# Offsets computed tile by tile, two visits ahead, in one sequence of 16 tile visits over both layers

## The edit

The steps of both layers form one sequence of 16 visits (layer, tile). The offsets of a tile are convolved, turned and copied two visits before its own, its distances and hats follow one visit before; only the first two tiles of layer A are made ahead of the first step. The sequence runs over the border of the layers, with layer A's last tiles finished inside layer B's first visits. ScalarE copies all nine chunks of a step at once, and it copies the turned offsets and the small means and variances; VectorE loses those. A position grid in the constants takes the place of the addition of the grid. The inverse roots come from GpSimd, by a power of -0.5, and layer B's third scales are worked out there entirely. Squares and statistics have buffers of their own.

```diff
-STEPS_L = TILES * QUADS
+VISITS = [(l, t) for l in range(2) for t in range(TILES)]
+STEPS = len(VISITS) * QUADS
...
+            def root(v, r, n):
+                return po.tensor_tensor(r, v, cst[:, C_ROOT:C_ROOT + 1].broadcast_to([P, n]), ALU.pow)
...
+            def om_evac(w, b=3):
+                act.wait_ge(off_done, w + 1)
+                if w >= 2:
+                    act.wait_ge(om_t_done, w - 1)
+                for h in range(2):
+                    ins = act.activation(om_sb[:, w % 2, h], bank[b + h][:, 0:P], ACT.Identity,
+                                         bias=offb[:, VISITS[w][0], h:h + 1])
+                ins.then_inc(om_ready, 1)
...
-                act.activation(s_src[:, n % 2, 0:8, :].rearrange("p c n -> p (c n)"),
-                               pair(0).rearrange("p b n -> p (b n)"), ACT.Copy).then_inc(L.s_ready, 1)
+                act.activation(s_src[:, n % 2].rearrange("p c n -> p (c n)"),
+                               psum[:, 0:3, :].rearrange("p b n -> p (b n)")[:, 0:CHUNKS * P], ACT.Copy).then_inc(s_ready, 1)
...
-            def off_conv(L, g, between={}):
+            def off_conv(w, b=3):
...
-                    for t4 in range(4):
+                    for q in range(QUADS):
                         for h in range(2):
-                            r, c = slice(h * CB, (h + 1) * CB), (4 * g + t4) * N
-                            src = out1[r, c:c + N].rearrange("p (i a b) -> p i a b", i=TILE_IMGS, a=IMG_H)
-                            dst = bank[(3, 6)[g] + h][t4 * OMP:(t4 + 1) * OMP, :].rearrange(
-                                "p (i a b) -> p i a b", i=TILE_IMGS, a=IMG_H)
-                            ins = mm(dst[:, :, y0:y1, x0:x1], offw[r, L.n, k, :], src[:, :, y0 + dy:y1 + dy, x0 + dx:x1 + dx],
+                            r, c = slice(h * CB, (h + 1) * CB), t * N + q * P
+                            src = out1[r, c:c + P].rearrange("p (i a b) -> p i a b", i=2, a=IMG_H)
+                            dst = bank[b + h][q * OMP:(q + 1) * OMP, 0:P].rearrange("p (i a b) -> p i a b", i=2, a=IMG_H)
+                            ins = mm(dst[:, :, y0:y1, x0:x1], offw[r, l, k, :], src[:, :, y0 + dy:y1 + dy, x0 + dx:x1 + dx],
                                      start=k == order[0], stop=k == order[-1])
...
+            for n in range(STEPS):                        # TensorE's order
+                v, q = n // QUADS, n % QUADS
+                a1, a2 = tile_of(v - 1, 0), tile_of(v - 2, 0)
+                u1, u2 = tile_of(v - 1, 1), tile_of(v - 2, 1)
+                if n + 1 < STEPS:
+                    turn(n + 1)
...
+                if q == 3 and v + 2 < len(VISITS):
+                    om_turn(v + 2)
+                if q == 0 and u1 is not None:
+                    mean2(u1)
+                if q == 1 and u1 is not None:
+                    var2(u1)
+                if q == 1 and a2 is not None:
+                    mean1(a2)
+                if q == 2 and u1 is not None:
+                    mean3(u1)
+                if q == 3 and u2 is not None:
+                    var3(u2)
+                if q == 3 and a2 is not None:
+                    var1(a2)
+                if n + 1 < STEPS:
+                    turn_ninth(n + 1)
+                    products(n + 1)
+                sums(n)
+                if a1 is not None and q != 2 or u1 is not None and q >= 2 or q == 1:
+                    pe.wait_ge(g_ready, min(2 * n + 4, 2 * STEPS))
+                if q < 2 and a1 is not None:
+                    conv3(LA, a1, q)
+                if q == 3 and a1 is not None:
+                    conv1(a1)
...
+                    conv3(LB, u1, q - 2)
+                if q == 1 and v + 2 < len(VISITS):
+                    off_conv(v + 2)
...
-            def evac8(L, n):
...
-                dv.tensor_copy(s_src[:, n % 2, 8, :], bank[2][:, 0:P]).then_inc(L.s8_ready, 1)
+            def distance(w):
+                dv.wait_ge(om_t_ready, w + 1)
+                for h in range(2):
+                    full = [P, QUADS, 2 * TAPS, IMG_W]
+                    base = cst[:, C_POS + h * 2 * HAT:C_POS + (h + 1) * 2 * HAT].rearrange("p (k s) -> p k s", s=IMG_W)
+                    ins = dv.tensor_tensor(hats[:, w % 4, h].rearrange("p q c k s -> p q (c k) s"),
+                                           spread(om_t[:, w % 2, h, :, 0:2 * TAPS], 3, full), spread(base, 1, full),
+                                           ALU.subtract)
+                ins.then_inc(d_ready, 1)
```

More of the change, by code:

```diff
@@ L271, in pair, with tile_of, passed @@
             return psum[:, b:b + 2, :]
-        def before(n, first):
-            return min(TILES, max(0, (n - first + QUADS - 1) // QUADS))
+        def tile_of(v, l):
+            return VISITS[v][1] if 0 <= v < len(VISITS) and VISITS[v][0] == l else None
+        def passed(n, l, lag, q):
+            return sum((v + lag) * QUADS + q < n for v in range(len(VISITS)) if VISITS[v][0] == l)
         @block.sync
@@ L305, in _ @@
             xt = x[:, :, :].rearrange("p k (h t n) -> p k h t n", h=2, t=TILES)
-            for t in range(TILES):
+            for t in [t for l, t in VISITS if l == 1]:
                 for k in range(KD):
@@ L316, in _, with root1, root2, scales3 @@
             po.memset(c3m[:], 0.0).then_inc(zeroed, 1)
+            step = Steps(po, pool_step)
+            def root(v, r, n):
+                return po.tensor_tensor(r, v, cst[:, C_ROOT:C_ROOT + 1].broadcast_to([P, n]), ALU.pow)
+            def root1(t):
+                po.wait_ge(LB.f_ve, t + 1)
+                root(small[:, R_F + 3, 0:8], small[:, R_F + 4, 0:8], 8).then_inc(LB.f_sd, 1)
+            def root2(t):
+                po.wait_ge(LB.g_ve, t + 1)
+                root(small[:, R_G + 3, 0:8], small[:, R_G + 4, 0:8], 8).then_inc(LB.g_sd, 1)
+            def scales3(t):
+                po.wait_ge(LB.z_ve, t + 1)
+                if t > 0:
+                    po.wait_ge(LB.z_scaled, 2 * t)
+                v, r, a, b = (small[:, R_Z + i, 0:32] for i in (1, 2, 3, 4))
+                step(root(v, r, 32))
+                step(po.tensor_tensor(b, r, r, ALU.mult))
+                step(po.tensor_tensor(b, b, v, ALU.mult))
+                step(po.tensor_scalar(b, b, -0.5, 1.5, ALU.mult, ALU.add))
+                step(po.tensor_tensor(a, b, r, ALU.mult))
+                for m in range(KD):
+                    ins = po.tensor_scalar(small[:, R_Z + 5, 16 * m:16 * m + 16], a[:, 16 * m:16 * m + 16],
+                                           p256[:, m, 4:5], None, ALU.mult)
+                ins.then_inc(LB.z_scale, 1)
+            for v in range(len(VISITS) + 1):
+                if tile_of(v - 1, 1) is not None:
+                    root2(tile_of(v - 1, 1))
+                if tile_of(v - 2, 1) is not None:
+                    scales3(tile_of(v - 2, 1))
+                if tile_of(v - 2, 0) is not None:
+                    root1(tile_of(v - 2, 0))
+            po.wait_ge(LB.z_ve, TILES)
+            root(small[:, R_Z + 1, 0:32], small[:, R_Z + 2, 0:32], 32).then_inc(LB.z_sd, 1)
         @block.scalar
@@ L370, in _ @@
             act.wait_ge(ld_par, par_loaded)
[L372 to L401, removed]
@@ new lines, in sigmoid, with distances @@
+            def sigmoid(w):
+                act.wait_ge(om_t_ready, w + 1)
+                if w >= 2:
+                    act.wait_ge(masked, w - 1)
+                act.activation(mask[:, w % 2], om_t[:, w % 2, :, :, 2 * TAPS:3 * TAPS].rearrange("p h q c -> p (h q) c"),
+                               ACT.Sigmoid).then_inc(mask_ready, 1)
+            def distances(w):
+                act.wait_ge(d_ready, w + 1)
+                v = hats[:, w % 4].rearrange("p h q c k s -> p (h q c k s)")
+                act.activation(v, v, ACT.Abs).then_inc(abs_ready, 1)
@@ L495, in _ @@
[L495 to L501, removed]
-                    c1_copy(t - 2)
-                if q == 0 and t >= 3:
-                    relu1(t - 3)
-                evac(LA, n + 1)
-                if n == 0:
-                    sigmoid(LA, 2)
-                    hat(LA, 2)
-                if n == 1:
-                    sigmoid(LA, 3)
-                    hat(LA, 3)
-                if q == 1 and t >= 1:
-                    relu_x(LA, t - 1, 0)
-                if q == 1 and t >= 2:
-                    square1(t - 2)
-                if q == 2 and t >= 1:
-                    relu_x(LA, t - 1, 1)
-                if q == 3 and t >= 2:
-                    sqrt1(t - 2)
@@ new lines, in _ @@
+            out1_relu(0)
+            out1_relu(1)
+            om_evac(0)
+            om_evac(1, 6)
+            om_copy(0)
+            sigmoid(0)
+            distances(0)
+            hat(0)
+            om_copy(1)
+            sigmoid(1)
+            distances(1)
+            hat(1)
+            act.wait_ge(t_done, 1)
+            evac_s(0)
+            evac_g(0, 0)
+            evac_g(0, 1)
+            for n in range(STEPS):
+                v, q = n // QUADS, n % QUADS
```

(253 more changed lines are left out.)

662 lines of the change are left out of this document (167 added, 495 removed).

## What the kernel has to compute

```python
out = relu(norm1(conv1x1(x, w1)))                 # 256 -> 64 channels
om  = conv3x3(out, w_off, pad=1) + b_off          # 27 rows: off_x, off_y, mask logits
mask = sigmoid(om[:, 18:27])
# bilinear samples of out at (grid + tap + offset), times mask, summed over 9 taps
out = einsum("bckij,ock->boij", sampled * mask, w2)
out = relu(norm2(out))
y   = relu(norm3(conv1x1(out, w3)) + x)           # 64 -> 256 channels
# layer A: norm = batch norm with given statistics
# layer B: norm = group norm with 32 groups, statistics of the data
```

## The kernel as it stood

| | before |
|---|---|
| measured time, median (lowest to highest of 3) | 610.92 us (610.57 to 613.45) |
| the profiled execution's own time | 611.15 us |
| its span in the profile | 609.3 us |
| TensorE matmul busy | 513.5 us (84%) |
| VectorE busy | 373.3 us (61%) |
| ScalarE busy | 333.2 us (55%) |
| GpSimd busy | 0.7 us |
| chain that ended last | TensorE 59%, VectorE 17%, ScalarE 8%, issue 7% |

### One profiled run, no edit

The page is one execution under the profiler, slowest core; times in us unless marked ns, Lnnn a source line. Parts: engine busy times, 40 slices in busy tenths (PEclk is TensorE's granted clock), DMA queues, the critical chain, the costliest instruction groups (busy, mean ns, idle before and its releaser), DMA issues.

```text
span 609.3 us, 14684 instructions
## 1 busy us (share of the span) xinstructions
PE 513.5 (84%) x6118; PEld 362.2 (59%) x6118; DVE 373.3 (61%) x658; ACT 333.2 (55%) x525; POOL 0.7 (0%) x5
## 2 busy tenths in 40 slices
PE   4799999999884799999999976888888788788540
PEld 1388988999633566666666532656656565565420
DVE  5821006000335776677877665656788898888956
ACT  1253334333536966867677648686656565665422
POOL 0000000000000000000000000000000000000000
PEclk9999999999996899999999997789998998988865
DMA  8999983670000000000000000000001010110203
GB/s 345 355 326 420 419 326 139 259 293 0 2 2 0 2 3 2 1 3 2 3 2 1 3 1 2 2 1 2 3 1 37 35 71 35 38 70 23 83 34 138
DMA packets 13404, 53.07 MB, mean 87 GB/s; under 512 B 2200, under 2 KB 2584, under 8 KB 9248
## 3 DMA queue, kind: packets, MB, share of 16 engines
q1 hardware_dynamic: 13200, 52.07, 22.3%
q10 hardware_dynamic: 144, 0.13, 0.1%
HBM read 43.81 MB, written 8.39 MB: 86 GB/s over the span
## 4 chain that ended last, share of the span: by engine, by line
PE 59%; DVE 17%; ACT 8%; issue 7%; SPq 5%; DMA 3%; ACTq 0%; DVEq 0%
PE psum L792 10%; PE psum L807 9%; PE psum L670 8%; PE psum L681 8%; PE psum L763 8%; PE psum L832 5%; DVE st L1150 3%; DMA arena<-in_w 3%; PE psum L734 2%; ACT arena L399 2%; PE psum L610 2%; DVE x L1278 2%; SPq L298 2%; DVE arena L1250 2%; ACT arena L401 2%
## 5 line engine op out<-in xcount | busy, mean ns | idle before, releaser
L807 PEld LDWEIGHTS psum<-s_src,g_sb 128*64 128x64 f32 x2560 | 84.0, 144 | 33.7 <-issue 15.8
L410 ACT ACTIVATE s_src<-psum 128x1024 f32<-128x1024 f32 x64 | 65.3, 1021 | 68.6 <-PE psum L763 68.4
L420 ACT ACTIVATE g_sb<-psum 128x640 f32<-128x640 f32 x128 | 83.6, 702 | 21.6 <-PE psum L792 21.5
L792 PE MATMUL psum<-c2w,out 64*64 64x320 f32 x1024 | 92.8, 477 | 0.4
L807 PE MATMUL psum<-s_src,g_sb 128*64 128x64 f32 x2560 | 92.9, 230 | 0.0
L1150 DVE TENSOR_TENSOR st<-arena 128x576 f32<-128x576 f32 x128 | 90.9, 751 | 0.4 <-ACT arena L401 0.4
L763 PE MATMUL psum<-cst,st 128*128 128x128 f32 x512 | 72.6, 287 | 7.8 <-ACT s_src L410 7.8
L763 PEld LDWEIGHTS psum<-cst,st 128*128 128x128 f32 x512 | 57.5, 145 | 36.2 <-issue 34.5
L356 ACT ACTIVATE s_src<-psum,b 128x128 f32<-128x128 f32 x128 | 36.6, 368 | 68.3 <-PE psum L670 68.3
L1080 DVE SCALAR_TENSOR_TENSOR st<-psum,st 128x256 f32<-128x256 f32 x16 | 7.7, 484 | 89.3 <-PE psum L681 88.8
L670 PEld LDWEIGHTS psum<-st,arena 128*128 128x128 f32 x512 | 59.4, 192 | 1.6 <-DMA arena<-in_w 0.7
(11 more groups left out here) (137 smaller groups left out, 563.0 us busy)
## 6 DMA issues: line engine op xcount, KB each, us to landing
arena<-in_w SPq DMA_DIRECT2D x32, 1024.0 KB, 10.3
x<-in_x SPq DMA_DIRECT2D x16, 512.0 KB, 10.0
out_y<-x SPq DMA_DIRECT2D x16, 512.0 KB, 3.0
c2w<-in_c2w SPq DMA_DIRECT2D x1, 640.0 KB, 15.3
cst<-in_consts SPq DMA_DIRECT2D x1, 324.0 KB, 15.5
offw<-in_offw SPq DMA_DIRECT2D x2, 144.0 KB, 14.3
c3w<-in_c3w SPq DMA_DIRECT2D x2, 128.0 KB, 14.2
c1w<-in_c1w ACTq DMA_DIRECT2D x1, 128.0 KB, 4.2
```

The costliest lines, as they stand in the source:

```text
L410: act.activation(s_src[:, n % 2, 0:8, :].rearrange("p c n -> p (c n)"), pair(0).rearrange("p b n -> p (b n)"), ACT.Copy).then_inc(L.s_read ...
L420: act.activation(g_sb[:, n % 2, i], pair((3, 6)[i])[:, :, 0:GW], ACT.Copy).then_inc(L.g_ready, 1)
L792: ins = mm(bank[(3, 6)[i] + h][tap * CB:(tap + 1) * CB, 0:GW], out1[r, c:c + PIX], c2w[r, L.n, tap, :], start=True, stop=True)
L807: ins = mm(bank[5][h * CB:(h + 1) * CB, c:c + PIX], g_sb[:, n % 2, i, h, j * CB:(j + 1) * CB], s_src[:, n % 2, chunk, i * PIX:(i + 1) * PI ...
```

## Expected

Layer A's steps were taken as bound by TensorE, layer B's with VectorE nearly full and TensorE short of work for about a sixth; 611 - 15 - 44 + 31 + 6 - 3 = 586 us, range 562 to 606.

## On the chip

Run time stayed within half a per cent, up by 0.5%.

The changed kernel takes 614.86 us (median of 20 runs, 609.73 to 618.68) against 611.3 us for the kernel before (20 runs): ratio 1.005, interval 1.0027 to 1.0073. It is slower by half a per cent, where 586 us were forecast. The profiled execution took 617.42 us, one of the longer ones, so differences read from its trace are up to 3 us above those of the medians; its span is 615.6 us.

A forecast was written before the change was run, and what follows sets the result against it.

The forecast's parts named there:

- The lead is 15 us shorter: Before layer A's first step: making only two tiles ahead shortens the lead by an estimated 15 us.
- The border closes and gives 44 us: Between the layers, about 346 to 400 us: of those 54 us some 10 remain as work, 44 go.
- Layer A's visits pay 31 us, from 3.6 us an offset convolution: Layer A's eight visits: offset convolution inside the steps, 3.6 us a tile plus 0.3 us for turns, costs 31 us more.
- Layer B's visits pay 6 us less 3 for the clock: Layer B: six visits carry offset convolutions, mostly inside present waits, costing 6 us, less 3 us for a better clock.
- VectorE about breaks even: VectorE loses the ninth copy, reciprocals and small copies, but gains distances and masks in every visit; about even.
- The slower side: Short matmuls over 6 us a tile; queues and GpSimd hop add 3 us per layer B visit: about 618 us; slower, chance 0.07.

## Looking back

### Why the prediction was wrong

The prediction was 586 us; the kernel measured 614.86 us against 611.3 us before, slower by half a per cent. **The main cause is the power on GpSimd** that makes the inverse roots. One call on 128x32 values takes 5.42 to 5.98 us and one on 128x8 values 1.64 to 2.19 us, and both stand in the dependences of layer B's group norms. With every power replaced by a multiplication of the same operands, on the same engine with the same waits, the kernel took 584.4 us, about 29 us less. A second cause is the order of VectorE's queue: with the sum for the third mean moved ahead of a mask and an addition, and the powers kept, it took 598.1 us. With both edits it took 572.5 us.

In the points below, the lead is the time up to the start of layer A's first sums, the border lies between layer A's last sums and layer B's first, layer B's steps run from the start of its first sums to that of its last, and the tail from there to the end. Their lengths are read from one trace of each kernel.

Point by point:

- *The lead is 15 us shorter.* Right in kind: the first sums start at 188.3 us instead of 199.1, 10.8 us earlier (at 185.1 to 189.9 us in the edits of the changed kernel).
- *The border closes and gives 44 us.* Right in mechanism, and 5 us too large: between the last sums of layer A and the first of layer B 45.2 us became 5.9, a gain of 39.3. The forecast had counted 54 us there, from 346 to 400 us, but layer B's first sums start at 389.6 us.
- *Layer A's visits pay 31 us, from 3.6 us an offset convolution.* The term was too large: 144 short matmuls take 1.99 us, 14 ns each, and not the 33 ns of the sums. The cost followed the columns, which don't change: the 576 long matmuls of before took 32.4 us for 16 tiles. A visit grew from 18.94 to 21.64 us, the stretch from layer A's first to its last sums by 17.0. That the convolution alone sets this isn't so either: two visits of layer A from which eight of nine taps were taken still took 21.22 us each, held by ScalarE's queue, which the prediction gave no price in layer A.
- *Layer B's visits pay 6 us less 3 for the clock.* This is the step that failed. Its steps took 28.1 us more (201.8 against 173.8). What was forecast to cost, the offset convolution, wasn't the price there: with eight of nine taps left out for layer B's tiles the kernel took 617.4 us, no less. What did cost stood in the sum at nothing. The power was taken for a change of engine that frees VectorE, and given no duration. Its 128x8 call lies between the second variance and the third mean, for which TensorE waits; the 128x32 call delays VectorE's queue ahead of it, though with that call alone made a multiplication layer B's steps fell only to 197.3 us. With every power a multiplication they took 182.6 us, with the queue's order changed as well 173.4, as before the change. The clock didn't get better either: 0.92 over layer B's steps instead of 0.94. In one late visit TensorE idled 2.1 and 2.6 us, and the products after the second gap took 2.41 us instead of 1.31.
- *The tail has no term in the sum.* It grew by 11.3 us, from 46.0 to 57.3: three calls of the long power, 5.4 us each, stand in the chain there with little to hide them. This is the same omission as in layer B's visits. With multiplications in their place it was 42.8 us.
- *VectorE about breaks even.* It was relieved more, by 36 us of busy time in all. But in layer B's visits its queue went on holding TensorE back: the mask waits for hats that ScalarE makes behind other work, and stands ahead of the sum that TensorE needs. With the sum first, layer B's steps took 184.6 us.
- *The slower side: short matmuls over 6 us a tile and 3 us more a visit from queues and the hop, 618 us.* The time came out near that, by half of that mechanism: 28.1 us over eight visits is 3.5 us each, and it goes when the power and the queue's order go (173.4 us); the matmuls were cheap, 1.99 us a tile. The hop to GpSimd alone has no price from a run, but the kernel with both edits keeps it and has lost nothing in layer B. The other 11.3 us are in the tail, of which the slower side said nothing. That 618 us is near the 614.86 measured is in part luck.

The gain looked for was real and was there: 50.1 us from lead and border. Layer A's steps took 17.0 us of it, layer B's 28.1, the tail 11.3, which is 6.3 us more than the gain in the two traces (3.6 us by the medians).

Going back to the old way of making the roots was no cure. With square roots on ScalarE, which now makes a sigmoid in every visit, the kernel took 639.4 us, with 26 table loads of 1.28 us. The page "ScalarE: Activation LUTs" of the Trainium skill, section "What ACT_TABLE_LOAD costs", gives 1283 ns for a load and about 1380 ns more for a drain. The load agrees with this trace to the nanosecond. No drain shows in it: a load of that run began 0.02 us after the copy ahead of it had ended, and the square root began 0.01 us after the load. That the power on GpSimd beats this doesn't make it cheap.

What stays open: how far the lower clock follows from the waits. The traces only divide the time. From the changed kernel to the one with both edits, layer B's steps lost 28.4 us; TensorE's idle time fell by 14.4 of them (27.9 to 13.5), and the same matmuls were busy for 14.0 less (173.9 to 159.9) at a clock of 0.98 instead of 0.92. No run moves the one without the other. Open too is what the 128x8 power costs by itself, as no run replaced it alone.

### What to carry to other kernels

When a change moves a small operation to an idle engine, give that operation a duration of its own before counting the relief: an idle engine's latency joins every dependence that the operation stands in, and eight or 32 elements say nothing about a power. Then read the queue that takes up the result: whatever stands between it and the operation that TensorE waits for (here a mask and an addition, which held the sum back by 3 us) belongs to the chain. Finely cut matmuls inside steps that have waits can cost nothing. In steps that TensorE bounds these took no more than their columns had before, but a second engine can be nearly as full: taking 1.6 us of them out of a visit gave back only 0.4 us.

### What the runs showed of the hardware

A power of float32 values on GpSimd took 1.64 to 2.19 us for 128x8 elements and 5.42 to 5.98 us for 128x32. A multiplication in its place took 0.30 and 0.58 us on average (0.20 to 0.75 and 0.24 to 0.81), about a sixth and a tenth of the power's means of 1.7 and 5.8 us. The page "GPSIMD Engine Reference" of the Trainium skill, in its opening, calls GpSimd the wrong choice for ordinary elementwise arithmetic and VectorE about twice as fast. In the changed kernel a 128x32 multiplication took 0.24 to 0.65 us on GpSimd and 0.19 us on VectorE, 1.3 to 3.4 times as long, a range on both sides of the page's figure.

A 64x32 matmul of 98 to 128 columns, with its weights loaded anew each time, cost 14 ns in a row of 144 (1.99 us) spread over eight parts of the array, though each took 256 ns to pass.

Taking out some 850 of TensorE's matmuls didn't shorten the kernel (617.4 us), and the granted clock over that stretch was 0.88 instead of 0.92, with TensorE idle for 35.6 us of layer B's steps instead of 27.9.
